# A gated delta rule in a fused layer kernel: decays spread by TensorE instead of by DMA, the preparatory stage reordered, the residual added in the projection, queries and keys scaled tile by tile

## The chip, the cores and the metric

The kernel is one program on 1 core of a Trainium2 chip. The time is the device time of that core in microseconds (us). Its engines run side by side, each with an instruction queue of its own: PE (TensorE, matrix products; its results go to PSUM), DVE (VectorE), ACT (ScalarE), POOL (GpSimd) and SP (SyncE, which here only issues DMAs). They wait for each other through semaphores. All other tiles lie in SBUF.

## The reference

The program is two layers of three blocks (attention, a second attention, a feed-forward block). Only the delta rule block of the second layer is touched. Cut to what matters:

```python
x = normalised output of the block before       # 8 sequences of 256 rows, 128 wide
q, k, v = (silu(conv4(normed @ W)) for W in (Wq, Wk, Wv))
beta = sigmoid(normed @ Wb)
g = -exp(A_log) * softplus(normed @ Wa + dt_bias)          # log of the decay, one per row and head
q, k = l2norm(q) * HK ** -0.5, l2norm(k)                   # 4 heads of 32
def _step(S, (q_t, k_t, v_t, g_t, b_t)):
    S = S * exp(g_t)
    v_eff = (v_t - k_t @ S) * b_t
    S = S + outer(k_t, v_eff)
    return S, q_t @ S
o = rmsnorm(scan(_step)) * norm_w * silu(normed @ Wg)
return x + o @ Wo
```

The kernel does not scan row by row. In a chunk of 128 rows it forms the matrix of decays between all pairs of rows, the products of keys with scaled keys and with queries, and the inverse of a unit lower triangular matrix, and carries the state from chunk to chunk.

## The kernel before

The 2048 rows are 16 tiles (n = 0 to 15) of 128 rows, two to a sequence (p = n // 2, c = n % 2). Each tile has 4 heads, and a tile's 4 matrices of 128 x 128 are one 128 x 512 operand. The program goes through blocks; between two blocks all engines meet at a barrier. Three blocks of the delta rule matter.

**The projection** (`delta_project_block`, L1624) makes q, k, v, the gate and the logits in 16 steps. PE multiplies, ACT copies, and DVE adds three taps of the convolution with a chain of three instructions a step (L1705), each reading two operands in SBUF. POOL only clears `padded`.

**The decay block** (`delta_decay_block`, L1712) computes, on small tiles, the decay of every row and head (`decay`, then turned to `aT`, 64 rows (tile, head) by 128 positions), the running product `pT`, `since`, and the reciprocal norms `rnorm`. POOL adds the residual (`g.x += g.xn`, L1761) and multiplies all of q by `rnorm` (L1764) and all of k by beta into `kb` (L1767). SP stores `aT` to DRAM (L1780).

**The rule block** (`delta_rule_block`, L1824) has two phases.

In the first phase, for each tile: SP loads the tile's four rows of decays from DRAM, broadcast to 128 partitions (`load_spread`, three buffers); DVE runs a scan over it (`scan`, L2252), which gives `DT`, the decays between pairs of rows; PE transposes the q, k, kb tiles (`turn`, L2026), ACT keeps them (`keep_turned`, L2178), PE multiplies them (`products_of`, L2038) into `ps_g`, and DVE multiplies these by `DT` into `LT` (L2260) and `AT` (L2261; for c = 0 it also scales k, L2264). `products_of(n)` waits for both multiplies of tile n - 1. SP stores `LT` to DRAM and after each second tile reads the diagonal blocks of 32 x 32 back as `block_LT` (L1984). When tiles 0 to 7 have theirs, POOL and DVE invert these blocks together by elimination (L1937, L1939): POOL its left four columns, DVE the rest, after tile n = 10 (`MIDWAY`). The results go to DRAM and come back as `inverse` (M by SP, L1959; its transpose MT by ACT's queue, L2213). The blocks of tiles 8 to 15 are inverted later by POOL alone, while the second phase runs; SP stores them (L1964) and loads them for sequences 4 to 7.

In the second phase PE goes through 11 pipelined steps. Step q finishes the inverse of sequence q (`below`, L2050, `gain`, L2062 and L2065), beside the solution of sequence q - 1 and the output of those before. `below(q, FIRST, c)` waits for sequence q's `lower`, M and MT. SP's queue is written out by hand and runs in order: an instruction that waits holds all behind it.

Of the kernel before, what the change touches and what calls it, by code (L numbers as in the profile page):

```python
# [8 lines left out]
F32 = mybir.dt.float32  # L9
# [6 lines left out]
P = 128  # L16
# [1695 lines left out]
def delta_decay_block(nc, g, d):  # L1712

    with ExitStack() as ctx:
# [14 lines left out]
        rnorm = s.sb("rnorm", [P, 2, NT * DH_])  # L1730
        aT = s.sb("aT", [NH, P])
# [3 lines left out]
        (chain, abs_ready, exp_ready, rate_ready, exponent_ready, decay_ready, squared, summed2, norm_ready, rn_ready, turned, pT_ready, p_turned,  # L1735
         row_ready, row_out, beta_ready, rnorm_ready, k_ready, scaled) = map(s.sem, (
             "chain", "abs_ready", "exp_ready", "rate_ready", "exponent_ready", "decay_ready", "squared", "summed2", "norm_ready", "rn_ready", "turned",
             "pT_ready", "p_turned", "row_ready", "row_out", "beta_ready", "rnorm_ready", "k_ready", "scaled"))
# [4 lines left out]
        def _(act):  # L1743
# [4 lines left out]
            for m, src in enumerate((d.q, d.k)):  # L1748
                if m:
                    act.wait_ge(summed2, m)  # L1750
                nc.scalar.activation(square[:], src[:], ACT.Square).then_inc(squared, 1)
            nc.scalar.activation(d.beta[:], d.logits[:, :, 0:DH_], ACT.Sigmoid).then_inc(beta_ready, 1)
# [5 lines left out]
        @block.gpsimd  # L1758
        def _(pool):
            beta = d.beta[:].rearrange("p n h -> p (n h)").unsqueeze(2).to_broadcast([P, NH, HK_])  # L1760
# [4 lines left out]
            pool.wait_ge(k_ready, 1)  # L1765
            pool.wait_ge(beta_ready, 1)
            nc.gpsimd.tensor_tensor(by_head(d.kb[:]), by_head(d.k[:]), beta, ALU.mult).then_inc(scaled, 1)  # L1767
            pool.wait_ge(scaled, 2)
# [7 lines left out]

        @block.sync
        def _(sp):
            sp.wait_ge(row_ready, 1)
            sp.dma_start(g.decay_rows.rearrange("(a b) -> a b", b=P), aT[:]).then_inc(row_out, 16)  # L1780
            sp.wait_ge(row_out, 16)

        @block.vector
        def _(dve):
# [19 lines left out]
            for m in range(2):  # L1804
                dve.wait_ge(squared, m + 1)
                nc.vector.tensor_reduce(norm2[:, m, :], by_head(square[:]), AX, ALU.add).then_inc(summed2, 1)
            dve.wait_ge(summed2, 2)
            nc.vector.tensor_scalar(norm2[:], norm2[:], 1e-6, None, ALU.add).then_inc(norm_ready, 1)
            dve.wait_ge(rn_ready, 1)
            rsqrt_refined(link, nc, rnorm[:], root[:], norm2[:], newton[:])  # L1810
            nc.vector.tensor_scalar(rnorm[:, 0, :], rnorm[:, 0, :], float(HK_) ** -0.5, None, ALU.mult).then_inc(rnorm_ready, 1)
            nc.vector.tensor_tensor(by_head(d.k[:]), by_head(d.k[:]), rnorm[:, 1, :].unsqueeze(2).to_broadcast([P, NH, HK_]), ALU.mult).then_inc(k_ready, 1)
            dve.wait_ge(turned, 1)
            link(nc.vector.tensor_copy(aT[:], ps_a[0:NH, 0:P]))

# [748 lines left out]
```

## Time and profile before

| | us |
|---|---|
| median of 3 runs | 1344.39 |
| lowest, highest | 1341.03, 1347.25 |
| the profiled execution | 1344.76 |
| its span, first to last instruction | 1343.0 |
| PE busy | 917.5 (68%) |
| DVE busy | 769.3 (57%) |
| ACT busy | 509.4 (38%) |
| POOL busy | 406.5 (30%) |

The profiled execution lies 0.4 us from the median, and 1.8 us of it lie outside its span. The shares are means over stages with different limits, so what the change is worth is read from the delta rule's stretch, 948 to 1247 us in the span. Times below are us from the span's start.
### The profile page before, as it was taken

To read this page: it belongs to the slowest core of one execution; us is meant where nothing else is said; L and a number is where in the kernel's file an instruction comes from. 1 tells how busy PE (TensorE), PEld (TensorE's weight loads), DVE (VectorE), ACT (ScalarE), POOL (GpSimd) and SP (SyncE) were. 2 spreads that over 40 slices of the span, in tenths; PEclk is the share of its full clock that TensorE was granted. 3 is DMA by queue.
4 is the path that set the end of the run, shared out by engine and by line. 5 is a ranking of instruction groups with operands and counts; after the bars stand their busy time and mean duration, and the time that the engine had idled before them with its cause. 6 is when DMAs were issued, how large, how long until landed. Compare 5 with 4: busy or idle time off the path is not lost. (4 is left out here: it accounts for less than half of the span.)

```text
span 1343.0 us, 18522 instructions
## 1 busy us (share of the span) xinstructions
PE 917.5 (68%) x5933; PEld 724.0 (54%) x5933; DVE 769.3 (57%) x2038; ACT 509.4 (38%) x1264; POOL 406.5 (30%) x543
## 2 busy tenths in 40 slices
PE   3269999973975899888639666373834318998175
PEld 3137777862663577666517445252412218997154
DVE  6824333233436577656444656887786852555886
ACT  2145554520431566667414324241763211222132
POOL 3313222312642233222136210443013518200443
PEclk8669999985896999999759869696775559998598
DMA  2089900001120000000112100000003663530000
GB/s 71 0 292 132 123 9 1 1 17 29 44 60 6 1 1 1 1 1 1 32 40 46 54 1 0 0 1 0 1 0 105 159 141 99 134 88 1 0 9 24
DMA packets 102829, 58.02 MB, mean 43 GB/s; under 512 B 30224, under 2 KB 95888, under 8 KB 102608
## 3 DMA queue, kind: packets, MB, share of 16 engines
q1 hardware_dynamic: 92464, 48.72, 17.0%
q0 software_dynamic: 2944, 6.04, 1.8%
q10 hardware_dynamic: 7328, 2.10, 0.7%
q8 instruction: 50, 0.82, 0.3%
q14 instruction: 43, 0.35, 0.1%
HBM read 35.89 MB, written 20.94 MB: 42 GB/s over the span
## 5 line engine op out<-in xcount | busy, mean ns | idle before, releaser
L1218 POOL TENSOR_TENSOR at_qkT<-at_part 128x512 f32<-128x512 f32 x48 | 60.9, 1269 | 143.6 <-DVE at_part L1285 143.6
L824 POOL TENSOR_SCALAR_AFFINE_SELECT cha_pr<-cha_pr 128x256 f32<-128x256 f32 x128 | 51.5, 410 | 150.0 <-ACT cha_pr L976 150.0
L1022 DVE RECIPROCAL cha_rden<-cha_ps_o 128x4 f32<-128x4 f32 x64 | 11.7, 183 | 141.4 <-PE cha_ps_o L892 141.4
L1313 DVE TENSOR_REDUCE at_negm<-at_ps_s 128x1 f32<-128x256 f32 (+1 forms) x144 | 45.8, 360 | 79.7 <-PE at_ps_s L1164 73.5
L1243 ACT ACTIVATE at_pr<-at_ps_s,at_negm 128x256 f32<-128x256 f32 (+1 forms) x144 | 60.1, 423 | 81.0 <-DVE at_negm L1313 58.3
L976 ACT ACTIVATE cha_pr<-cha_ps_s 128x384 f32<-128x384 f32 x128 | 58.8, 489 | 36.2 <-PE cha_ps_s L874 36.2
L1160 PE MATMUL at_ps_s<-at_qkT 128*128 128x256 f32 (+1 forms) x288 | 68.7, 349 | 0.0
L427 POOL DMA_INDIRECT moe_xs<-x_rows,m_source x46 | 44.3, 963 | 60.9 <-POOLq L69 47.5
L1187 PE MATMUL at_ps_o<-at_V,at_prT 128*128 128x128 f32 x448 | 61.8, 276 | 0.0
L518 ACT ACTIVATE moe_h<-moe_hb 128x512 f32<-128x512 f32 x46 | 29.0, 630 | 82.8 <-DVE moe_hb L549 82.8
L1254 ACT ACTIVATE at_pr<-at_pr,at_inv 128x256 f32<-128x256 f32 (+1 forms) x144 | 58.1, 457 | 0.1
L549 DVE TENSOR_TENSOR moe_hb<-moe_ps_h,early_b 128x512 f32<-128x512 f32 x46 | 31.8, 692 | 45.8 <-PE moe_ps_h L471 45.8
L436 POOL DMA_INDIRECT y_rows<-moe_ys,m_target x46 | 45.0, 979 | 41.7 <-DVE moe_ys L553 36.2
L890 PE MATMUL cha_ps_o<-cha_V,cha_pr 128*128 128x128 f32 x256 | 55.0, 297 | 2.0 <-DVE cha_o L1023 2.0
L209 POOL TENSOR_TENSOR ffln_rstd<-ffln_var_eps,all_neg_half 128x4 f32<-128x4 f32 x8 | 8.2, 1030 | 158.5 <-DVE ffln_var_eps L188 158.5
L1135 PE MATMUL at_ps_q<-all_xnT,early_w_qk 128*128 128x256 f32 x192 | 53.0, 406 | 4.3 <-DVE at_part L1285 4.2
L1146 PE MATMUL at_ps_v<-at_w_vo,all_xnT 128*128 128x512 f32 (+1 forms) x96 | 43.3, 535 | 18.2 <-ACT at_V L1228 10.7
L1187 PEld LDWEIGHTS at_ps_o<-at_V,at_prT 128*128 128x128 f32 x448 | 55.7, 192 | 0.1
L471 PE MATMUL moe_ps_h<-early_W,moe_xsT 128*128 x92 | 53.5, 671 | 2.0 <-DVE moe_xsT L543 1.8
L890 PEld LDWEIGHTS cha_ps_o<-cha_V,cha_pr 128*128 128x128 f32 x256 | 41.2, 195 | 17.2 <-issue 16.0
L891 PE MATMUL cha_ps_o<-cha_V,cha_pr 128*128 128x128 f32 x256 | 50.3, 279 | 0.0
L892 PE MATMUL cha_ps_o<-cha_V,cha_pr 128*128 128x128 f32 x256 | 50.1, 278 | 0.0
(430 smaller groups left out, 2673.6 us busy)
## 6 DMA issues: line engine op xcount, KB each, us to landing
inverse_planes<-all_zeros SPq DMA_DIRECT2D x1, 8256.0 KB, 73.1
dlr_inverse<-inverse_planes SPq DMA_DIRECT2D x26, 256.0 KB, 4.9
dlr_spread<-decay_rows SPq DMA_DIRECT2D x16, 256.0 KB, 4.0
lt_planes<-all_xnT SPq DMA_DIRECT2D x16, 256.0 KB, 2.9
dlr_lower<-lt_planes SPq DMA_DIRECT2D x16, 256.0 KB, 3.6
early_W<-in_L_ffn_W SPq DMA_DIRECT2D x1, 2048.0 KB, 10.8
early_b<-in_L_ffn_b SPq DMA_DIRECT2D x1, 2048.0 KB, 15.2
x_rows<-all_xn SPq DMA_DIRECT2D x8, 256.0 KB, 2.3
```

Of the source, the lines that this page charges most:

```text
L471: nc.tensor.matmul(ps_h[:, j % 2, :], lhsT=xsT[:, j // GROUP % 2, j % GROUP * P:(j % GROUP + 1) * P], rhs=g.W1[:, bass.ds(expert[j] * F_, ...
L824: nc.gpsimd.affine_select(out=diag, in_=diag, compare_op=ALU.is_ge, fill=0.0, base=0, pattern=[[0, 2], [1, P]], channel_multiplier=-1).the ...
L890: nc.tensor.matmul(out[:, 0], lhsT=p[:, 0:P], rhs=v[:, 0], start=True, stop=True)
L891: nc.tensor.matmul(out[:, 1], lhsT=p[:, P:T], rhs=v[:, 0], start=True, stop=False)
L892: nc.tensor.matmul(out[:, 1], lhsT=p[:, T:T + P], rhs=v[:, 1], start=False, stop=True).then_inc(summed, 1)
L976: nc.scalar.activation(pr[:, i % SR, :], ps_s[:, i % GR, 0:T + P], ACT.Exp).then_inc(expd, 1)
L1135: ins = nc.tensor.matmul(ps_q[:, i % 2, u % 2 * T:(u % 2 + 1) * T], lhsT=w.qk[:, u * D:(u + 1) * D], rhs=g.xnT[:, b * T:(b + 1) * T], star ...
L1160: ins = nc.tensor.matmul(out, lhsT=qkT[:, b % NBUF, h, j * P:(j + 1) * P], rhs=qkT[:, b % NBUF, k, 0:out.shape[1]], start=True, stop=not c ...
L1187: ins = nc.tensor.matmul(summed_into(i, j), lhsT=prT[:, i % 2, m * P:(m + 1) * P], rhs=V[:, b % NBUF, k, h * D:(h + 1) * D], start=(h == 0 ...
L1218: nc.gpsimd.tensor_tensor(qkT[:, b % NBUF, 2 * c:2 * c + u, :].rearrange("p u t -> p (u t)"), part[:, i % 2, 0, 0:u * T], part[:, i % 2, 1 ...
L1243: ins = nc.scalar.activation(pr[:, i % SOFT, span(j)], ps_s[:, i % 2, span(j)], ACT.Exp, bias=negm[:, i % SOFT, j:j + 1], accum_out=total[ ...
L1254: ins = nc.scalar.activation(pr[:, k, span(j)], pr[:, k, span(j)], ACT.Copy, scale=inv[:, k, j:j + 1])
```

## The change

- The residual is added by POOL in the projection block, in four pieces, after its memset.
- In the decay block the exponential of the decay stands on ACT ahead of the square of k; DVE turns and scans the decays between its two reductions; `since` comes before the reciprocal norms. The two multiplies on POOL and the store of `aT` are gone; `aT` and `rnorm` are kept for the next block.
- In the rule block PE spreads the decays: `spread_decays(n)` is four products of a column of the identity, broadcast, with `aT`, into `ps_h` and `ps_y` in turn. The scan reads PSUM. The loads of spreads are gone from SP's queue.
- POOL scales q and forms kb tile by tile at the start of the rule block, ahead of its memset, and `turn(n)` waits for tile n.
- The loads of M for sequences 0 to 2 move in SP's queue from behind the last tile to ahead of the store of tile 12.

```diff
 (delta_project_block, POOL)
+            for k in range(4):
+                tiles = slice(k * NT // 4, (k + 1) * NT // 4)
+                nc.gpsimd.tensor_tensor(g.x[:, tiles, :], g.x[:, tiles, :], g.xn[:, tiles, :], ALU.add)
 (delta_decay_block, ACT)
+            nc.scalar.activation(square[:], d.q[:], ACT.Square).then_inc(squared, 1)
+            act.wait_ge(exponent_ready, 1)
+            nc.scalar.activation(decay[:], poly[:], ACT.Exp, scale=-1.0).then_inc(decay_ready, 1)
+            act.wait_ge(summed2, 1)
+            nc.scalar.activation(square[:], d.k[:], ACT.Square).then_inc(squared, 1)
+            nc.scalar.activation(d.beta[:], d.logits[:, :, 0:DH_], ACT.Sigmoid)
             act.wait_ge(norm_ready, 1)
             nc.scalar.activation(root[:], norm2[:], ACT.Sqrt).then_inc(rn_ready, 1)
-            act.wait_ge(exponent_ready, 1)
-            nc.scalar.activation(decay[:], poly[:], ACT.Exp, scale=-1.0).then_inc(decay_ready, 1)
 (delta_decay_block, POOL and SP)
-            nc.gpsimd.tensor_tensor(g.x[:], g.x[:], g.xn[:], ALU.add)
-            pool.wait_ge(rnorm_ready, 1)
-            nc.gpsimd.tensor_tensor(by_head(d.q[:]), by_head(d.q[:]), rnorm[:, 0, :].unsqueeze(2).to_broadcast([P, NH, HK_]), ALU.mult).then_inc(scaled, 1)
-            nc.gpsimd.tensor_tensor(by_head(d.kb[:]), by_head(d.k[:]), beta, ALU.mult).then_inc(scaled, 1)
-            pool.wait_ge(scaled, 2)
-            sp.dma_start(g.decay_rows.rearrange("(a b) -> a b", b=P), aT[:]).then_inc(row_out, 16)
 (delta_rule_block, SP)
-                sp.dma_start(spread[:, n % SPREADS, :], rows.broadcast_to([P, W])).then_inc(spread_in[n % SPREADS], 16)
+                if n == MIDWAY + 2:
+                    for k in range(RING):
+                        sp.wait_ge(blocks_out[k], 32)
+                        load_inverse(k, 0)
-                if n + SPREADS < 2 * SEQS:
-                    load_spread(n + SPREADS)
 (delta_rule_block, POOL)
+            for n in range(2 * SEQS):
+                q, k, kb = (m[:, n, :].rearrange("p (h k) -> p h k", h=DH_) for m in (d.q, d.k, d.kb))
+                nc.gpsimd.tensor_tensor(q, q, d.rnorm[:, 0, n * DH_:(n + 1) * DH_].unsqueeze(2).to_broadcast([P, DH_, HK_]), ALU.mult).then_inc(q_scaled, 1)
+                nc.gpsimd.tensor_tensor(kb, k, d.beta[:, n, :].unsqueeze(2).to_broadcast([P, DH_, HK_]), ALU.mult).then_inc(kb_made, 1)
 (delta_rule_block, PE)
+                pe.wait_ge(q_scaled, n + 1)
+                pe.wait_ge(kb_made, n + 1)
+            def spread_decays(n):
+                if n >= 2:
+                    pe.wait_ge(scanned, n - 1)
+                for h in range(DH_):
+                    row = n * DH_ + h
+                    ins = nc.tensor.matmul(spread[n % 2][:, h * P:(h + 1) * P], lhsT=g.ident[0:NT * DH_, row:row + 1].to_broadcast([NT * DH_, P]),
+                                           rhs=d.aT[:], start=True, stop=True)
+                ins.then_inc(spread_made, 1)
 (delta_rule_block, DVE)
-                nc.vector.tensor_tensor_scan(flat(DT[:, n % DTS]), spread[:, n % SPREADS, :], d.ident4[:], 0.0, ALU.mult, ALU.add).then_inc(scanned, 1)
+                nc.vector.tensor_tensor_scan(flat(DT[:, n % DTS]), spread[n % 2][:], d.ident4[:], 0.0, ALU.mult, ALU.add).then_inc(scanned, 1)
```

PE's queue at the start of the rule block before (`ps_t` takes the transposes, `ps_g` the products):

```order
L2026 MATMUL dlr_ps_t<-all_ident,dl_q 128x128
L2026 MATMUL dlr_ps_t<-all_ident,dl_k 128x128
L2026 MATMUL dlr_ps_t<-all_ident,dl_kb 128x128
L2026 MATMUL dlr_ps_t<-all_ident,dl_q 128x128
L2026 MATMUL dlr_ps_t<-all_ident,dl_k 128x128
L2026 MATMUL dlr_ps_t<-all_ident,dl_kb 128x128
L2038 MATMUL dlr_ps_g<-dlr_T_first 128x128 x8
```

and in the changed kernel:

```order
L2116 MATMUL dlr_ps_h<-dl_aT,all_ident 128x128 x4
L2003 MATMUL dlr_ps_t<-all_ident,dl_q 128x128
L2003 MATMUL dlr_ps_t<-all_ident,dl_k 128x128
L2003 MATMUL dlr_ps_t<-all_ident,dl_kb 128x128
L2116 MATMUL dlr_ps_y<-dl_aT,all_ident 128x128 x4
L2003 MATMUL dlr_ps_t<-all_ident,dl_q 128x128
L2003 MATMUL dlr_ps_t<-all_ident,dl_k 128x128
L2003 MATMUL dlr_ps_t<-all_ident,dl_kb 128x128
L2015 MATMUL dlr_ps_g<-dlr_T_first 128x128 x8
```

Four products a tile stand ahead of that tile's three transposes, in the queue on which the products of the tile before also wait.

SP's queue before, from the first tile after the elimination to the first loads of M (L1964 stores the inverted blocks, L1977 stores `LT`):

```order
L1964 DMA inverse_planes<-all_xn 32x32x32 x4
L1977 DMA lt_planes<-all_xnT 128x4x128
L1948 DMA dlr_spread<-decay_rows 128x512
L1984 DMA dlr_block_LT<-lt_planes 32x32x32
L1977 DMA lt_planes<-all_xnT 128x4x128
L1948 DMA dlr_spread<-decay_rows 128x512
L1977 DMA lt_planes<-all_xnT 128x4x128
L1984 DMA dlr_block_LT<-lt_planes 32x32x32
L1977 DMA lt_planes<-all_xnT 128x4x128 x2
L1984 DMA dlr_block_LT<-lt_planes 32x32x32
L1959 DMA dlr_inverse<-inverse_planes 128x4x128 x6
```

and in the changed kernel:

```order
L1937 DMA inverse_planes<-all_xn 32x32x32 x4
L1952 DMA lt_planes<-all_xnT 128x4x128
L1957 DMA dlr_block_LT<-lt_planes 32x32x32
L1932 DMA dlr_inverse<-inverse_planes 128x4x128 x6
L1952 DMA lt_planes<-all_xnT 128x4x128 x2
L1957 DMA dlr_block_LT<-lt_planes 32x32x32
L1952 DMA lt_planes<-all_xnT 128x4x128 x2
L1957 DMA dlr_block_LT<-lt_planes 32x32x32
```

The six loads of M now stand ahead of the stores of tiles 12 to 15 and of the last two loads of `block_LT`.

## Rows read from the trace of the kernel before

**Rows 1.** Windows: stretch, length, busy PE, PEld, DVE, ACT, POOL, clock, DMA share, GB/s.

```profile
956.00:990.00 34.00, 26.31 (x112) 14.47 (x110) 30.78 (x44) 28.06 (x71) 0.11 (x1) 0.97 0.00 1
...
1022.00:1060.00 38.00, 22.38 (x210) 15.83 (x206) 29.48 (x41) 16.99 (x60) 5.34 (x13) 0.50 0.69 173
...
1111.00:1225.00 114.00, 112.97 (x959) 111.53 (x959) 51.16 (x121) 28.64 (x80) 33.55 (x62) 0.98 0.34 91
```

**Rows 2.** Tile `conv`: minimum/median/maximum ns, first and last start.

```profile
L1705 DVE SCALAR_TENSOR_TENSOR dlp_conv<-dlp_padded,all_d_taps,dlp_conv x48: 746/752/753, 951.6 to 986.9; 128x512 f32<-128x512 f32 x48
```

**Rows 3.** Timeline of the projection, the decay block and the rule block's start.

```profile
948.11 0.96 POOL L1642 MEMSET dlp_padded<- 128x1036 f32 x1 [3.36 <-POOLq L69]
...
989.86 1.28 ACT L1745 ACT_TABLE_LOAD   x1 [0.73 <-PEq L69]
989.89 4.49 POOL L1761 TENSOR_TENSOR all_x<-all_x,all_xn 128x2048 f32<-128x2048 f32 x1 [40.82 <-POOLq L69]
989.90 4.56 DVE L1788 TENSOR_TENSOR dld_z<-dl_logits,all_d_dt_bias 128x64 f32<-128x64 f32 x1 [2.22 <-PEq L69]
...
994.98 0.26 ACT L1747 ACTIVATE dld_u<-dld_az 128x64 f32<-128x64 f32 x1 [3.62 <-DVE dld_az L1790]
...
1008.80 2.28 DVE L1812 TENSOR_TENSOR dl_k<-dl_k,dld_rnorm 128x2048 f32<-128x2048 f32 x1
...
1011.31 3.54 DVE L1816 TENSOR_TENSOR_SCAN dld_pT<-dld_aT,all_ones 64x128 f32<-64x128 f32 x1
1014.54 3.75 POOL L1767 TENSOR_TENSOR dl_kb<-dl_k,dl_beta 128x2048 f32<-128x2048 f32 x1
...
1019.56 0.95 POOL L2012 MEMSET all_xn<- 128x1024 f32 x1 [1.27 <-POOLq L69]
```

**Rows 4.** Tile `DT`: durations in ns, and what its engine waited for (us, times).

```profile
L2252 DVE TENSOR_TENSOR_SCAN dlr_DT<-dlr_spread,all_d_ident x16: 1198/1225/1226, 1023.0 to 1100.7; 128x512 f32<-128x512 f32 x16
L2260 DVE TENSOR_TENSOR all_xnT<-dlr_ps_g,dlr_DT x16: 664/667/692, 1025.3 to 1104.6; 128x512 f32<-128x512 f32 x16
...
  DMA dlr_spread<-decay_rows: 26.9, 10
```

**Rows 5.** Timeline, DVE and POOL at tile 10 and round the elimination.

```profile
1053.72 0.27 POOL L1937 TENSOR_TENSOR dlr_outer<-dlr_block_LT,all_xn 128x31 f32<-128x31 f32 x1 [31.78 <-DMA dlr_block_LT<-lt_planes]
...
1056.97 1.29 POOL L1937 TENSOR_TENSOR dlr_outer<-dlr_block_LT,all_xn 128x108 f32<-128x108 f32 x1
...
1058.01 0.67 DVE L2260 TENSOR_TENSOR all_xnT<-dlr_ps_g,dlr_DT 128x512 f32<-128x512 f32 x1
...
1058.82 0.36 POOL L1937 TENSOR_TENSOR dlr_outer<-dlr_block_LT,all_xn 128x104 f32<-128x104 f32 x1
...
1060.75 0.27 DVE L1937 TENSOR_TENSOR dlr_outer<-dlr_block_LT,all_xn 128x27 f32<-128x27 f32 x1
...
1080.66 0.92 DVE L1940 COPY all_xn<-all_xn 128x896 f32<-128x896 f32 x1
```

**Rows 6.** Timeline of PE, products of a tile and the first `below`.

```profile
1035.66 1.24 PE L2038 MATMUL dlr_ps_g<-dlr_T_first 32*128 32x128 f32 x16 [0.86 <-DVE dlr_AT L2261]
...
1111.55 3.39 PE L2050 MATMUL dlr_ps_g<-dlr_inverse,dlr_lower 128*128 128x128 f32 x16 [7.08 <-DMA dlr_inverse<-inverse_planes]
```

**Rows 7.** Timeline of SP's queue after the elimination.

```profile
1090.76 0.31 SPq L1984 DMA_DIRECT2D dlr_block_LT<-lt_planes  x1
...
1108.40 3.88 SPq L1959 DMA_DIRECT2D dlr_inverse<-inverse_planes  x6
```

**Rows 8.** Tile `inverse`: landing times of its DMAs.

```profile
DMA to landing us min/median/max: 3.0/5.1/9.3
```

**Rows 9.** Timeline, POOL's second elimination and what follows it.

```profile
1110.63 0.24 POOL L1937 TENSOR_TENSOR dlr_outer<-dlr_block_LT,all_xn 128x31 f32<-128x31 f32 x1 [18.26 <-DMA dlr_block_LT<-lt_planes]
...
1156.94 2.15 SPq L1959 DMA_DIRECT2D dlr_inverse<-inverse_planes  x4
...
1163.82 2.00 PE L2050 MATMUL dlr_ps_g<-dlr_inverse,dlr_lower 128*128 128x128 f32 x16
```

More of the change, by code:

```diff
@@ L1734, in delta_decay_block @@
         ps_p = s.ps("ps_p", [P, 512])
[L1735 to L1738, printed above, removed]
+        (chain, abs_ready, exp_ready, rate_ready, exponent_ready, decay_ready, squared, summed2, norm_ready, rn_ready, turned, pT_ready,
+         p_turned) = map(s.sem, ("chain", "abs_ready", "exp_ready", "rate_ready", "exponent_ready", "decay_ready", "squared", "summed2", "norm_ready", "rn_ready", "turned", "pT_ready", "p_turned"))
         block = ctx.enter_context(nc.Block())
@@ L1803, in _ @@
             nc.vector.tensor_tensor(poly[:], poly[:], rate[:].unsqueeze(1).to_broadcast([P, NT, DH_]), ALU.mult).then_inc(exponent_ready, 1)
[L1804 to L1812, printed above, removed]
+            dve.wait_ge(squared, 1)
+            nc.vector.tensor_reduce(norm2[:, 0, :], by_head(square[:]), AX, ALU.add).then_inc(summed2, 1)
             dve.wait_ge(turned, 1)
@@ L1816, in _ @@
             nc.vector.tensor_tensor_scan(pT[:], aT[:], g.ones[0:NH, :], 1.0, ALU.mult, ALU.mult).then_inc(pT_ready, 1)
+            dve.wait_ge(squared, 2)
+            nc.vector.tensor_reduce(norm2[:, 1, :], by_head(square[:]), AX, ALU.add).then_inc(summed2, 1)
+            dve.wait_ge(summed2, 2)
+            nc.vector.tensor_scalar(norm2[:], norm2[:], 1e-6, None, ALU.add).then_inc(norm_ready, 1)
             dve.wait_ge(pT_ready, 1)
-            nc.vector.memset(aT[:, 0:1], 0.0).then_inc(row_ready, 1)
+            nc.vector.memset(aT[:, 0:1], 0.0)
             dve.wait_ge(p_turned, 1)
             nc.vector.tensor_copy(d.since[:].rearrange("p n h -> p (n h)"), ps_p[:, 0:NH])
+            dve.wait_ge(rn_ready, 1)
+            rsqrt_refined(link, nc, rnorm[:], root[:], norm2[:], newton[:])
+            nc.vector.tensor_scalar(rnorm[:, 0, :], rnorm[:, 0, :], float(HK_) ** -0.5, None, ALU.mult)
+            nc.vector.tensor_tensor(by_head(d.k[:]), by_head(d.k[:]), rnorm[:, 1, :].unsqueeze(2).to_broadcast([P, NH, HK_]), ALU.mult)
 def delta_rule_block(nc, g, d):
@@ L1841, in delta_rule_block @@
         T3_second = s.sb("T3_second", [P, SEQS, 3, P])
-        SPREADS = 3
-        spread = s.sb("spread", [P, SPREADS, W])
         DTS, LTS = 2, 4
@@ L1877, in delta_rule_block @@
         ps_y = s.ps("ps_y", [P, 512])
+        spread = (ps_h, ps_y)
         ps_x = ps_g[:, 0:2, :]
@@ L1887, in delta_rule_block @@
              "gated", "out_turned", "out_stored", "out_made", "added", "weighted"))
-        spread_in = [s.sem(f"spread_in{k}") for k in range(SPREADS)]
+        spread_made, q_scaled, kb_made = map(s.sem, ("spread_made", "q_scaled", "kb_made"))
         lt_out = [s.sem(f"lt_out{n}") for n in range(2 * SEQS)]
@@ L1964, in blocks_away @@
                 sp.dma_start(diagonals(g.inverse_planes, inverse_plane(p, k, 0), 2 * DH_), blocks[at:at + SB]).then_inc(blocks_out[p], 16)
-            for n in range(SPREADS):
-                load_spread(n)
             for n in range(2 * SEQS):
                 p, c = divmod(n, 2)
+                if n == MIDWAY + 2:
+                    for k in range(RING):
+                        sp.wait_ge(blocks_out[k], 32)
+                        load_inverse(k, 0)
                 if n == MIDWAY + 1:
@@ L1987, in _ @@
                             load_lower(early)
-            for p in range(BATCH):
-                if p >= RING:
-                    load_lower(p)
+            for p in range(RING, BATCH):
+                load_lower(p)
                 sp.wait_ge(blocks_out[p], 32)
                 load_inverse(p, 0)
-                if p >= RING:
-                    load_inverse(p, 1)
+                load_inverse(p, 1)
             sp.wait_ge(left_ready, 2)
```

30 lines of the change are left out of this document (8 added, 22 removed).

## The prediction

> **What bounds the kernel now.** I read the windows by stage first, then the timeline of the delta rule, then the tiles. In the projection DVE is busy 30.78 of 34 us [rows 1], with 48 chained instructions of 0.752 us from 951.6 to 987.7 [rows 2]: DVE bounds it. In the decay block the reader is to follow two chains [rows 3]: DVE's first instruction, on 64 columns, takes 4.56 us beside POOL's 4.49, so it stood still while POOL added; and after the reciprocal norms POOL works last, to 1014.54 + 3.75 = 1018.29, and the rule block starts 1.27 later. In its first phase the multiply into `LT` goes from 1025.28 for tile 0 (5.72 after the block's start) to 1058.01 for tile 10, so 3.27 us a tile [rows 3 to 5], and DVE waited 26.9 us for spreads in ten places [rows 4]. The elimination runs on DVE from 1060.75 to 1081.58 [rows 5]; I call this end e. In the second phase PE is busy 112.97 of 114 us [rows 1]. But one thing in it doesn't come from PE: sequence 4 needs the blocks that POOL inverts from 1110.63 on; their loads are issued at 1156.94, and PE starts sequence 4 at 1163.82 without a gap [rows 9]. With the median landing of 5.1 [rows 8] they were there some 1 to 2 us before they were needed. So POOL's second batch is hidden only just.
>
> **The change part by part**, against the profiled execution's own 1344.76.
>
> 1. *Residual in the projection.* 2048 columns took 4.49 [rows 3], so about 4.5 us in four pieces, from the memset's end at 949.07. DVE's chain starts at 951.6 and is then never idle, with two SBUF inputs each, like the add. 2.5 us of the adds are free, and what is left, 2.1, holds DVE up and with it the block. Bounds: 0 (POOL gives way for good), 4.5. I take 2.1, since DVE's first row of the decay block shows it waiting for the whole of a POOL instruction. **+2.1.**
>
> 2. *Decay block.* Without the add, DVE's first three small instructions are done in 0.7 us; then ACT's table load and a small activation (1.28 + 0.23) come last, and ACT's `u` starts 1.5 after the block's start instead of 994.98 - 989.86 = 5.1 [rows 3]. All behind it on DVE and ACT comes 3.6 earlier: the exponential of the decay falls into ACT's wait for the first reduction, and DVE's turn and scan into the wait for the square of k, 2 us wide. The scan took 3.54 only because POOL held it [rows 3]; alone it is well below 1 us by its 128 columns against 1.22 for 512 [rows 4]. If it took all of 3.54, 1.8 would stick out. So DVE's multiply of k ends at 1011.08 - 3.6 = 1007.5, and nothing comes after it: POOL's end at 1018.29 is replaced. **-10.8.** The store of `aT` and the last table load lay beside this.
>
> 3. *Start of the rule block.* Before, `LT` of tile 0 came 5.72 after it, behind a DMA. Now PE has two spreads, two transposes and the products ahead of it. A 128 x 128 product at the low clock is 3.39 / 8 = 0.42 us [rows 6], a spread 1.7; transposes about 0.64 a tile. Sum: 2 x 1.7 + 2 x 0.64 + 1.24 + 0.2 = 6.1, or 5.2 if the clock rises on the way; POOL's pair for a tile is about 2 x 3.75 / 16 = 0.5, up to 0.9 with fixed cost, and leads. Taken: 5.7. **0** (-0.5 to +0.4).
>
> 4. *The loop to tile 10.* DVE alone needs 1.22 + 0.61 + 0.61 (starts of successive instructions, less than the 0.67 of each) and 0.4 for the scaling of k at every second tile: 2.83 and 2.50, mean 2.67. The ring from DVE's last multiply over PE's products is 0.14 + 1.24 + 0.18 + 0.61 + 0.68 = 2.85 at the low clock, 2.2 at the full one. PE's own queue is 1.17 + 1.7 + 0.64 and gaps = 3.7 at the low clock, and about 2.0 at the full. At the low clock PE would thus never be idle. It was at 0.50 with 22.38 of 38 us busy, but at 0.97 in the projection with 26.31 of 34, and rose soon after 1111.55, when it began to work without gaps [rows 1]. So I expect the high level, and DVE as the bound: 26.7 for ten tiles instead of 32.7. **-6.0** (+4.3 at the low level throughout).
>
> 5. *Elimination.* Same work. POOL's head start shrinks with the pace from 7.0 to about 4.1. Against that, a scan whose input lies in PSUM should not hold POOL: POOL's row of 1.29 stood beside a scan from SBUF, its 0.36 beside a multiply from PSUM [rows 5]. If it holds POOL all the same, that is 0.9 twice. The Trainium skill, *SBUF — State Buffer*, section "Who interferes with whom", says that a DVE instruction with at most one SBUF input doesn't contend with POOL; by it the 0.9s are nothing, as I have it. **+0.3.**
> So e comes 2.1 - 10.8 + 0 - 6.0 + 0.3 = 14.4 earlier, at 1067.2.
>
> 6. *From e to sequence 4.* The first phase's rest gets much shorter, since no scan waits for a spread (two of the longest waits were here), and M is loaded early: PE could start the second phase about 15 after e instead of 30. But that is hidden: sequence 4 then waits for POOL. What counts is when the last `block_LT` lands, 1110.63 - 1081.58 = 29.1 after e before. Now SP issues M's six loads once `block_LT` of sequence 5 has gone, 9.2 after e as before [rows 7], and only then the stores of tiles 12 to 15, which all wait behind these loads. Low: 9.2 + 3.9 + two rounds of store and reload at 3 and 2.6 = 23. High: the six loads double in issue time against MT's loads and the store lands after 9.3 [rows 8]: 35. Taken 27, since MT's loads are under way too. From POOL's start to sequence 4: between 46.3 + 5.1 = 51.4 and 53.2 [rows 9], plus 1.3 for DVE's gating multiplies, which now fall into POOL's batch: 53.3. Sum 80.3 after e, where it was 82.2. **-1.9.**
>
> 7. *PE's stop.* PE arrives at sequence 4 some 12 us early and stands. It then starts at the low clock again. In 1111 to 1225 the mean was 0.98: about 4.6 us at half speed, so 2.3 lost. **+2.2.** Behind it the steps are as before.
>
> Sum: -14.4 - 1.9 + 2.2 = -14.1: 1344.8 - 14.1 = 1330.7, say **1331**.
>
> **The rivals.**
>
> *A, as summed,* 1331, with 1325 to 1337 as its own range. Chance 0.50.
>
> *B, the clock stays low in the loop.* PE's queue then sets 3.7 a tile: +10.3 and +0.4 at the start, 1341. For it: the products use 32 rows each, and this phase was at 0.50 throughout. Against it: PE would be busy all the time, which it nowhere is for long at 0.50. The Trainium skill, *TensorE: Matmul & The Clock Gate*, "Part 4: PE-mode transpose", says that the full clock doesn't engage for transposes; a quarter of the loop's PE time is transposes, so by that rule B is likelier. The projection, transposes included, was at 0.97, but no row has them apart. Chance 0.17.
>
> *C, M's loads delay the last blocks.* POOL starts 35 after e: +8, 1339. Chance 0.12.
>
> *D, the better end of the DMA sum:* POOL starts at 23 and the restart costs less, 1326. Chance 0.12.
>
> *E, slower.* The spread's products are dearer than any I price: if at the low clock each pays its load in full beside its stream (0.42 + 0.42), a tile costs PE 1.17 + 3.4 + 0.64 = 5.2, ten tiles 52 instead of 26.7: 1356. It decides from 4.1 us a tile. Against it: the like products at 1111.55 have new weights each and still take 0.42. Chance 0.05. The rest, 0.04, is what I don't see.
>
> **How the numbers follow.** Likeliest is A, 1331. B and C reach to 1341, D to 1326 with its tail below; 1323 to 1342 leaves out E, the tail of D and the unseen. A measurement can tell about 0.5%, 6.7 us, from no change, so "faster" is below 1337.7: A, D, and a third of B and C (clock low for a part of the loop): 0.70. Within 0.5%: 0.22. Slower: 0.08.
>
> **What would show it.** The add's pieces at 949 to 955, and the last `conv` some 2 later. DVE's last multiply ending 17.6 after the decay block's start. A clock near 1.00 between tiles 2 and 10 and 2.6 to 2.9 a tile (B: 3.7 at 0.50). POOL's second batch starting about 27 after e (C: 35). PE idle some 12 us before sequence 4: if it isn't, step 6 is wrong, and the gain is larger than 20. What would make all of it wrong is a new wait in the first phase, on POOL's tiles or on the stores of `LT`.

## The result, and the profile after

| | us |
|---|---|
| before, median of 12 runs | 1343.59 (1340.5 to 1347.25) |
| changed, median of 12 runs | 1346.76 (1344.32 to 1355.05) |
| ratio, 95% interval | 1.0033 (1.0017 to 1.0049) |
| changed, the profiled execution | 1348.48, span 1346.7 |

The change gave nothing: a third of a per cent is lost, less than this measurement was said to tell from no change, and 16 us lie between the forecast and the median. First the windows of the changed kernel: stretch, length, busy time of PE, PEld, DVE, ACT and POOL, clock, DMA share, GB/s.

```profile
956.00:990.00 34.00, 27.25 (x113) 14.90 (x112) 31.90 (x45) 28.14 (x71) 0.00 (x0) 0.97 0.00 1
1012.00:1060.00 48.00, 47.43 (x312) 38.10 (x311) 33.20 (x41) 17.26 (x60) 18.78 (x49) 0.50 0.30 76
1111.00:1225.00 114.00, 98.45 (x827) 96.99 (x826) 47.69 (x111) 23.47 (x66) 35.39 (x63) 0.93 0.32 80
1165.00:1172.00 7.00, 7.00 (x47) 7.00 (x48) 0.42 (x1) 1.98 (x6) 0.00 (x0) 0.73 0.75 223
```

The second line is the one to stop at. In the first phase PE was 59% busy before [rows 1]; now it has work in 47.43 of 48 us, and the granted clock is 0.50 (1.2 GHz) throughout. The third shows 15.5 us in the second phase in which PE has nothing to do, where it was full before. The timeline of the changed kernel in the order of the program:

```profile
948.68 5.38 POOL L1645 TENSOR_TENSOR all_x<-all_x,all_xn 128x512 f32<-128x512 f32 x4
...
991.49 1.28 ACT L1746 ACT_TABLE_LOAD   x1 [0.72 <-PEq L69]
...
1006.68 2.28 DVE L1802 TENSOR_TENSOR dl_k<-dl_k,dl_rnorm 128x2048 f32<-128x2048 f32 x1
1010.17 0.40 POOL L1981 TENSOR_TENSOR dl_q<-dl_q,dl_rnorm 128x128 f32<-128x128 f32 x1 [56.11 <-POOLq L69]
...
1017.28 0.69 DVE L2250 TENSOR_TENSOR all_xnT<-dlr_ps_g,dlr_DT 128x512 f32<-128x512 f32 x1 [0.96 <-PE dlr_ps_g L2015]
...
1018.49 3.30 DVE L2254 TENSOR_TENSOR dl_k<-dl_k,dlr_DT 128x128 f32<-128x128 f32 x1
...
1033.63 2.07 PE L2116 MATMUL dlr_ps_h<-dl_aT,all_ident 64*128 64x128 f32 x8
...
1033.90 0.69 DVE L2250 TENSOR_TENSOR all_xnT<-dlr_ps_g,dlr_DT 128x512 f32<-128x512 f32 x1 [0.94 <-PE dlr_ps_g L2015]
1036.46 1.24 PE L2015 MATMUL dlr_ps_g<-dlr_T_second 32*128 32x128 f32 x16
...
1037.90 0.69 DVE L2250 TENSOR_TENSOR all_xnT<-dlr_ps_g,dlr_DT 128x512 f32<-128x512 f32 x1 [0.94 <-PE dlr_ps_g L2015]
...
1080.27 0.93 DVE L1919 COPY all_xn<-all_xn 128x896 f32<-128x896 f32 x1
...
1112.36 0.24 POOL L1916 TENSOR_TENSOR dlr_outer<-dlr_block_LT,all_xn 128x31 f32<-128x31 f32 x1 [20.34 <-DMA dlr_block_LT<-lt_planes]
...
1164.88 3.78 PE L2027 MATMUL dlr_ps_g<-dlr_inverse,dlr_lower 128*128 128x128 f32 x16 [15.55 <-DMA dlr_inverse<-inverse_planes]
```

From them a ledger of the two executions, each term the difference of two starts, after less before [rows 3 to 5, 9]. The end e of the elimination is read here, and in all kernels below, from the start of the next multiply into `LT` (tile 11), which lies within 0.1 us of it:

| stretch | before | after | difference | forecast |
|---|---|---|---|---|
| up to the projection's memset | 948.1 | 947.8 | -0.4 | 0 |
| memset to the decay block | 41.8 | 43.7 | +2.0 | +2.1 |
| decay block | 29.7 | 18.7 | -11.0 | -10.8 |
| rule block to `LT` of tile 0 | 5.7 | 7.1 | +1.4 | 0 |
| tiles 0 to 10 | 32.7 | 40.6 | +7.9 | -6.0 |
| to the end of the elimination, e | 23.5 | 23.2 | -0.3 | +0.3 |
| e to POOL's second batch | 29.1 | 31.2 | +2.1 | -2.1 |
| second batch to the last gate (PE's wait for it at 1243.26 before, 1247.44 after) | 132.6 | 135.1 | +2.5 | +2.3 |
| the rest | 101.5 | 101.0 | -0.5 | 0 |

So 9.4 us are won before the rule block, and 9.3 are lost again in it up to tile 10; behind e it gets worse, not better. The last three rows are of use for all that follows: in every kernel run here the last gate comes 132.5 to 139.4 us after POOL's second batch starts, and the end 101.0 to 102.5 after that. Each kernel is therefore read by two distances: tile 0 to tile 10, and e to the second batch.

### The profile page after: what moved, and what is told of

It reads as the page before. It is cut to its first block and busy times, and to the rows that moved or that the text cites. A ratio compares the mean times of both kernels' runs of the same rounds, so it can differ in the third digit from the quotient of the medians.

```text
span 1346.7 us, 18805 instructions
## 1 busy us (share of the span) xinstructions
PE 953.9 (71%) x6061; PEld 755.8 (56%) x6061; DVE 768.2 (57%) x2038; ACT 507.3 (38%) x1262; POOL 409.7 (30%) x576
## 5 line engine op out<-in xcount | busy, mean ns | idle before, releaser
L890 PE MATMUL cha_ps_o<-cha_V,cha_pr 128*128 128x128 f32 x256 | 55.0, 297 | 2.0 <-DVE cha_o L1023 2.0
L1469 PE MATMUL ff_ps_g<-all_wguT,ff_xqT 128*128 128x352 f32 x64 | 29.6, 548 | 29.3 <-DVE ff_h L1593 20.0
L891 PE MATMUL cha_ps_o<-cha_V,cha_pr 128*128 128x128 f32 x256 | 50.3, 279 | 0.0
## 6 DMA issues: line engine op xcount, KB each, us to landing
inverse_planes<-all_zeros SPq DMA_DIRECT2D x1, 8256.0 KB, 66.9
```

The lines of the kernel that those rows point to most:

```text
L890: nc.tensor.matmul(out[:, 0], lhsT=p[:, 0:P], rhs=v[:, 0], start=True, stop=True)
L891: nc.tensor.matmul(out[:, 1], lhsT=p[:, P:T], rhs=v[:, 0], start=True, stop=False)
```

## The experiments

The theories, by the numbers that the expectations use: (1) the four f32 products of a tile make PE the bound of the first phase, (1a) since the clock did not rise; (3) M's six early loads hold back the last tiles' stores; and, found on the way, (4) POOL's row of scalings holds a DVE instruction. The rivals were that DVE's and POOL's own chain sets the pace, or that the residual in the projection is what is lost. The kernel before was run again beside each group of experiments: 1343.33, 1344.70 and 1344.65 us. So one or two us between kernels of different groups say little, and the ratios, each against its own group's runs of the kernel before, are the better measure. In the expectations the "values" that GpSimd scales are `kb`, the keys times beta.

**Spreading over 128 rows.** Rows 64 to 127 are zeros, cleared by one more memset on DVE in the decay block.

```diff
-                    ins = nc.tensor.matmul(spread[n % 2][:, h * P:(h + 1) * P], lhsT=g.ident[0:NT * DH_, row:row + 1].to_broadcast([NT * DH_, P]),
-                                           rhs=d.aT[:], start=True, stop=True)
+                    ins = nc.tensor.matmul(spread[n % 2][:, h * P:(h + 1) * P], lhsT=g.ident[:, row:row + 1].to_broadcast([P, P]),
+                                           rhs=d.aT_all[:], start=True, stop=True)
```

> The change as it is, but the four spreading products of a tile run over all 128 rows (64 rows of decays and 64 rows of zeros) where they ran over 64. Nothing else differs. The trace of the changed kernel shows TensorE without idle time in the first phase of the rule and the granted clock at 0.50 there. Theory 1a (the clock stays at 1.2 GHz since the products use half of the rows): the clock now rises within the phase, the 2.0 us of a tile's four products halve, a tile's step falls from 4.0 us to between 3.0 and 3.3, the tenth tile of products comes some 7 to 10 us earlier and the time falls to about 1337 to 1340. Rival (the rows do not matter, the clock follows something else, or the step is not TensorE's): the clock stays at 0.50 and the time is that of the changed kernel, 1346.8 within 1.

Measured: 1337.36 us, ratio 0.9962 (0.9946 to 0.9978). A window in its first phase, and a tile's spread:

```profile
1024.00:1044.00 20.00, 17.37 (x200) 14.71 (x199) 18.50 (x27) 10.19 (x36) 0.47 (x2) 0.93 0.48 120
```
```profile
1010.53 1.92 PE L2116 MATMUL dlr_ps_y<-dl_aT,all_ident 128*128 128x128 f32 x8
...
1031.91 1.16 PE L2116 MATMUL dlr_ps_y<-dl_aT,all_ident 128*128 128x128 f32 x8
```

The clock rises, the spread takes 1.16 us where it took 2.07, tiles 0 to 10 take 31.6 us for 40.6, and the time is 9.4 below that of the changed kernel. The rows by themselves save nothing: ahead of the rise a spread takes 1.92 to 2.05. Adding rows of zeros, work that gives nothing, makes the kernel faster by way of the clock. The transposes, which hold PE for 0.83 of a tile's 4.0 us in the changed kernel, are the same in both.

**Bf16 spreading.** The decay is split into two bf16 numbers, one below the other on 128 rows; one bf16 column picks both.

```diff
+            link(nc.vector.tensor_copy(d.aT_parts[0:NH, :], aT[:]))
+            nc.vector.tensor_tensor(d.aT_parts[NH:P, :], aT[:], d.aT_parts[0:NH, :], ALU.subtract)
+            nc.vector.tensor_tensor(d.pick[:], g.ident_b[:, 0:NH], g.ident_b[:, NH:P], ALU.add)
...
+                    ins = nc.tensor.matmul(spread[n % 2][:, h * P:(h + 1) * P], lhsT=d.pick[:, row:row + 1].to_broadcast([P, P]),
+                                           rhs=d.aT_parts[:], start=True, stop=True)
```

> The change as it is, but each decay is split into two bf16 numbers stacked on 128 rows, and a bf16 column that picks both halves spreads them: bf16 products in one pass in place of f32 products. Two small VectorE copies are added ahead of the rule, about 0.3 us. Theory 1 (TensorE at 1.2 GHz sets the step of the first phase, by the 2.0 us of the four f32 products): the products fall to about a quarter, 0.5 us a tile, the step from 4.0 us to about 2.9, where VectorE or GpSimd is next; ten tiles give 7 to 11 us, and the time falls to about 1336 to 1340. Rival (the step is set by VectorE's and GpSimd's chain, or by waits for PSUM buffers, and TensorE is only as long as it is waited for): the step stays within 0.4 us of 4.0 and the time above 1343.

Measured: 1335.97 us, ratio 0.9941 (0.9919 to 0.9964).

```profile
1024.00:1044.00 20.00, 15.42 (x154) 11.88 (x154) 18.48 (x25) 8.50 (x30) 1.31 (x2) 0.50 0.43 110
```
```profile
1032.87 0.61 PE L2119 MATMUL dlr_ps_h<-dl_aT_parts,dl_pick 128*128 128x128 bf16 x4
```

Here the clock stays at 0.50, and the pace is 2.85 a tile, since PE's queue has room now. So it is PE's time a tile that counted; the clock is one way to shorten it and fewer passes another. From tile 0 to tile 1 the two kernels take 7.0 and 8.7 us, which the expectations did not have; more on that below.

**M's loads back at their old place.**

```diff
-                if n == MIDWAY + 2:
-                    for k in range(RING):
-                        sp.wait_ge(blocks_out[k], 32)
-                        load_inverse(k, 0)
...
-            for p in range(RING, BATCH):
-                load_lower(p)
+            for p in range(BATCH):
+                if p >= RING:
+                    load_lower(p)
```

> The change as it is, but the six loads of inverted blocks stand in SyncE's queue where the kernel before has them, behind the loads of the last blocks to invert. Theory 3 (the six loads, 5.4 us to land, hold back the storing and reloading of the last blocks, by which GpSimd's second batch starts 31.2 us after the first elimination where the kernel before has 29.1): the second batch starts some 2 us earlier and the time falls by about 2 us, to 1344.8. Rival (the start of the second batch is set by something else, such as the store of its last block): no change, 1346.8. A second rival: the loads now come too late for TensorE's first sequences of the second phase and the time is up to 2 us longer.

Measured: 1339.32 us, ratio 0.9974 (0.9956 to 0.9992), so some 7 less than the changed kernel and not 2. SP's queue of the changed kernel, and of this one, then this one's second batch on POOL and the start of its second phase on PE:

```profile
1090.24 0.30 SPq L1957 DMA_DIRECT2D dlr_block_LT<-lt_planes  x1
1090.59 5.38 SPq L1932 DMA_DIRECT2D dlr_inverse<-inverse_planes  x6
1096.00 2.85 SPq L1952 DMA_DIRECT2D lt_planes<-all_xnT  x2
1105.74 0.32 SPq L1957 DMA_DIRECT2D dlr_block_LT<-lt_planes  x1
1106.11 1.11 SPq L1952 DMA_DIRECT2D lt_planes<-all_xnT  x2
1109.66 0.32 SPq L1957 DMA_DIRECT2D dlr_block_LT<-lt_planes  x1
```
```profile
1088.25 0.30 SPq L1953 DMA_DIRECT2D dlr_block_LT<-lt_planes  x1
1088.60 1.12 SPq L1948 DMA_DIRECT2D lt_planes<-all_xnT  x2
1093.68 0.32 SPq L1953 DMA_DIRECT2D dlr_block_LT<-lt_planes  x1
1094.05 1.12 SPq L1948 DMA_DIRECT2D lt_planes<-all_xnT  x2
1099.63 0.32 SPq L1953 DMA_DIRECT2D dlr_block_LT<-lt_planes  x1
1099.99 3.45 SPq L1932 DMA_DIRECT2D dlr_inverse<-inverse_planes  x6
```
```profile
1102.15 0.24 POOL L1916 TENSOR_TENSOR dlr_outer<-dlr_block_LT,all_xn 128x31 f32<-128x31 f32 x1 [12.19 <-DMA dlr_block_LT<-lt_planes]
...
1103.26 3.11 PE L2025 MATMUL dlr_ps_g<-dlr_inverse,dlr_lower 128*128 128x128 f32 x13 [10.44 <-DMA dlr_inverse<-inverse_planes]
```

All up to e is the same (tiles 0 to 10 take 40.6 in both), and POOL's second batch starts 22.9 after e in place of 31.2: 8.3 us. The loads take 5.4 us of SP's queue (their issue; the expectation called it their landing), and from the two stores behind them to the reload it is 9.7 us where it is 5.1 without; 2.0 come back in the next round (3.6 for 5.6). Counted from e, the loads now go out 11.2 later, and PE waits 10.4 us for them ahead of the second phase, but then has no stop at sequence 4. It starts the phase at 1103.26, 1.1 behind POOL's second batch, as it does in the kernel before (1111.55, 0.9 behind): the last reload and M's loads are neighbours in SP's queue, and both chains start with them and reach sequence 4 nearly together: from the second batch to the last gate it is 135.2 us here and 135.1 in the changed kernel. Loading M earlier only moves PE's wait from the start of the phase to its middle.

**Spreading by DMA, all the rest of the change kept,** and the same with M's loads back. The decays go through DRAM as before, out of the reordered decay block.

```diff
-                nc.vector.tensor_tensor_scan(flat(DT[:, n % DTS]), spread[n % 2][:], d.ident4[:], 0.0, ALU.mult, ALU.add).then_inc(scanned, 1)
+                nc.vector.tensor_tensor_scan(flat(DT[:, n % DTS]), spread[:, n % SPREADS, :], d.ident4[:], 0.0, ALU.mult, ALU.add).then_inc(scanned, 1)
...
+            for n in range(SPREADS):
+                load_spread(n)
```

> All of the change but its first part: the decays are again stored to HBM and spread by DMA, as in the kernel before; the residual in the projection, the order of the preparatory stage, the scaling by tile and the early loads of inverted blocks stay. The decay block gets its store back, about 2.5 to 3 us, and the first tile its load. Theory 1 (the other parts give what they were forecast to give, and the loss lies in the spreading by TensorE): the decay block is still some 7 to 8 us shorter than before, the loop returns to 3.3 us a tile, the first elimination ends 4 to 7 us earlier than in the kernel before, and the time is 1337 to 1342. Rival 2 (the scaling by tile and GpSimd's additions cost in the loop what the decay block saves): the loop stays above 3.8 us a tile, and the time is 1344 to 1348.

> The kernel that spreads by DMA with all other parts of the change (1342.7 us; its GpSimd starts the second batch 33.6 us after the first elimination), with the six loads of inverted blocks back at their old place. Theory 3 as it now stands (the six early loads hold back the last blocks to invert, 8.3 us in the pair of runs with TensorE's spreading): the second batch starts 4 to 8 us earlier and the time falls to 1335 to 1339. Rival (with the loads of the spread decays in the same queue, those set the last tiles and the early loads cost little): within 1.5 us of 1342.7.

Measured: 1342.68 us, ratio 0.9992 (0.9967 to 1.0018), just above what was expected, from runs between 1335 and 1350; with the loads back 1336.70, ratio 0.9938 (0.992 to 0.9956). Tiles 0 to 10 take 33.8 and 32.2 us: the loop's loss lies in the spreading by PE and not in POOL's scaling by tile. From e to the second batch it is 33.5 and 28.8; SP's queue of the first shows the six loads at their dearest:

```profile
1081.37 8.03 SPq L1946 DMA_DIRECT2D dlr_inverse<-inverse_planes  x6
```

Against the kernel before, the second of them is the change without its two losing parts, and gains 8. Its 28.8 against 22.9 with PE's spreading shows what that is good for: the tiles behind e no longer wait for spreads. That gain is real, and the six loads had buried it.

**The two cures together:** bf16 spreading and late loads.

> The bf16 spreading (1336.0 us, first elimination 9 us earlier than in the changed kernel) and the late loads (1339.3 us, second batch 8.3 us closer to the first elimination) together. If the two causes are separate (theory 1 shortens the stretch to the first elimination, theory 3 the stretch behind it), the gains add: the first elimination ends at the time of the bf16 kernel, the second batch starts 23 to 25 us behind it in place of 29, and the time is 1329 to 1332. Rival (what stands between the batches now is VectorE's own last tiles and not the queue, or TensorE's work of the first four sequences becomes the bound): 1333 to 1336.

Measured: 1330.07 us, ratio 0.9883 (0.9865 to 0.9902). The gains nearly add, 16.7 us for 10.8 and 7.4: 34.3 us for the ten tiles, 25.4 from e to the second batch.

**The residual out of the projection,** in the changed kernel and in the one with both cures: the four additions stand behind POOL's scalings in the rule block.

```diff
 (delta_project_block, POOL)
-            for k in range(4):
-                tiles = slice(k * NT // 4, (k + 1) * NT // 4)
-                nc.gpsimd.tensor_tensor(g.x[:, tiles, :], g.x[:, tiles, :], g.xn[:, tiles, :], ALU.add)
 (delta_rule_block, POOL, ahead of the memset)
+            for k in range(4):
+                tiles = slice(k * NT // 4, (k + 1) * NT // 4)
+                nc.gpsimd.tensor_tensor(g.x[:, tiles, :], g.x[:, tiles, :], g.xn[:, tiles, :], ALU.add).then_inc(residual, 1)
```

> The changed kernel with the residual additions alone moved into the rule's block. If the projection's 2.0 us carry through to the end: 1344.8. If they are taken back by VectorE's first tiles beside the longer work of GpSimd: 1346.8 within 0.7.

> Bf16 spreading, late loads, and GpSimd's four residual additions moved out of the projection into the rule's block, behind its scaling of queries and values and ahead of its first memset. If the additions cost the projection what the ledger of the two traces says (2.0 us between the projection's start and the decay block's), the time is 2 us below that of bf16 spreading with late loads, 1327 to 1330. Rival (in the rule's block the additions run beside VectorE's first tiles and hold those by as much): equal to that kernel within 1.

Measured: 1348.93 us, ratio 1.0041 (1.002 to 1.0061), and 1333.14 us, ratio 0.9899 (0.988 to 0.9918). The medians lie 2 and 3 above those with the additions in the projection, but the intervals overlap, so it is shown only that the expected 2 us did not come. From the memset to `LT` of tile 0 they are 2.1 and 2.5 us shorter, as the ledger had it, and tiles 0 to 10 take 4.9 us more in each. What takes it is DVE's scaling of tile 0's keys, first of the changed kernel with the additions late, with POOL's memset behind its row, then of the other:

```profile
1013.34 8.18 DVE L2256 TENSOR_TENSOR dl_k<-dl_k,dlr_DT 128x128 f32<-128x128 f32 x1
...
1021.43 0.95 POOL L1989 MEMSET all_xn<- 128x1024 f32 x1
```
```profile
1012.09 11.13 DVE L2257 TENSOR_TENSOR dl_k<-dl_k,dlr_DT 128x128 f32<-128x128 f32 x1
```

The same instruction takes 0.28 at the other even tiles. In both it ends as POOL's row of instructions ends (POOL's memset begins at 1021.43 and at 1023.13). In the changed kernel itself it took 3.30 and ended at 1021.79, POOL's memset there being at 1021.57. It is not work but a wait, charged to the instruction.

The row alone is not enough for it. In the kernel that spreads by DMA, DVE's same instruction beside the same row of POOL's:

```profile
1014.94 0.31 DVE L2259 TENSOR_TENSOR dl_k<-dl_k,dlr_DT 128x128 f32<-128x128 f32 x1
1015.06 0.45 POOL L2000 TENSOR_TENSOR dl_kb<-dl_k,dl_beta 128x128 f32<-128x128 f32 x1
```

POOL's row goes on to 1024.01 there. In both kernels with DMA spreading DVE gets in between two of POOL's instructions, and beside its scans, which read SBUF there, single ones of POOL's take 1.31 to 1.35 us. What decides whether it gets in is not shown by any run.

**POOL's scalings paced,** which is the test of that: four tiles at once, then three each time DVE has scaled the keys of an even tile.

```diff
             for n in range(2 * SEQS):
+                if n in (4, 7, 10, 13):
+                    pool.wait_ge(kd_ready, (n - 1) // 3)
```

> The changed kernel with GpSimd's 32 scalings of queries and values paced: four tiles ahead at once, then three tiles each time VectorE has scaled the keys of an even tile. Nothing else differs. In the trace of the changed kernel VectorE's scaling of tile 0's keys (0.28 us elsewhere) lasts 3.30 us and ends just where GpSimd's row of scalings ends; where the residual additions follow them it lasts 8.18 us. Theory 4 (VectorE's operation with both inputs in SBUF cannot start while GpSimd's run back to back): the scaling takes 0.3 us, the second tile of products comes 2.8 to 3.0 us behind the first and not 5.7, the first elimination ends 2.9 us earlier, and the time falls by 2 to 3 us, to 1344 to 1345. Rival (the long row is another thing, such as a wait of the profile's own, or the tile waits for TensorE's products, 4.0 us apart): the second tile of products comes 4.0 us behind the first, gain 1.7 us or less, time 1345 to 1347.

Measured: 1347.23 us, ratio 1.0014 (1.0003 to 1.0026), within the noise of the changed kernel and above what the theory expected.

```profile
1024.00:1044.00 20.00, 20.00 (x139) 16.10 (x135) 13.16 (x18) 7.19 (x27) 6.40 (x18) 0.50 0.36 87
```
```profile
1017.63 0.28 DVE L2256 TENSOR_TENSOR dl_k<-dl_k,dlr_DT 128x128 f32<-128x128 f32 x1
```

Theory and rival are both right in half. The wait is gone, 3.30 to 0.28; but tile 1 comes 4.0 behind tile 0, as all others, since PE sets the pace: it is busy in 20.00 of 20 us. Where PE does not, the wait should count in full:

> Bf16 spreading and late loads (1330.1 us; its second tile of products comes 8.7 us behind the first) with GpSimd's scalings paced. Theory 4: the step falls to 2.9 us, the first elimination ends 5.8 us earlier and the time is 1324 to 1326. Rival: within 2 us of 1330.1.

Measured: 1327.02 us, ratio 0.9857 (0.9835 to 0.9879), 3 us less than without the pacing and one above the expectation. Ten tiles take 28.4 us for 34.3, the whole that was expected; the median gives back 3.1 of it, and the profiled execution 6.1 (1327.70 for 1333.80). These two medians are of four runs each, and spread over four to five us, so the difference of the distances is the better reading.

**All of it:** the same with one addition of the residual behind each paced group, and once with the 128 rows in f32 in place of bf16.

```diff
+                if n in (6, 9, 12, 15):
+                    tiles = slice((n // 3 - 2) * NT // 4, (n // 3 - 1) * NT // 4)
+                    nc.gpsimd.tensor_tensor(g.x[:, tiles, :], g.x[:, tiles, :], g.xn[:, tiles, :], ALU.add).then_inc(residual, 1)
```

> The kernel before this one with GpSimd's four residual additions moved out of the projection, one behind each paced group of scalings. With the row of scalings broken up, the 2 us that the additions cost the projection are kept: 1322 to 1324. Rival (an addition of 1.3 us beside VectorE's tiles holds a scaling of keys each time): equal to the kernel before it, 1324 to 1326.

> As the kernel before this one, but with f32 spreading over 128 rows in place of bf16. In the run with 128 rows the granted clock was 0.87 in the first phase and the tiles came 2.63 us apart, against 0.54 and 2.85 us with bf16. If the clock rises here too, fifteen tiles give 2 to 3 us more: 1320 to 1322. If it does not, the products take 2.0 us a tile again, the tiles come 4.0 us apart, and the time is 1333 to 1336.

Measured: 1322.73 us, ratio 0.9837 (0.9814 to 0.9859), and 1323.33 us, ratio 0.9846 (0.9823 to 0.9869). These beat the kernel before by 21 to 22 us and the changed one by 23 to 24. The same window of the two:

```profile
1024.00:1044.00 20.00, 13.71 (x132) 10.11 (x126) 18.27 (x32) 7.43 (x27) 14.52 (x35) 0.50 0.59 155
```
```profile
1024.00:1044.00 20.00, 14.67 (x189) 12.33 (x181) 19.13 (x29) 9.43 (x34) 15.56 (x35) 1.00 0.58 145
```

PE is about as busy in both, and has twice the clock in the second. Tiles 0 to 10 take 28.2 and 27.0 us: DVE is the bound in both, so the clock is worth only 1.2 there. The f32 spreads lose more than that ahead of tile 0, where the clock is still low: from the memset to `LT` of tile 0 it is 66.8 us for 64.6. The 1320 to 1322 that were expected did not come, and the medians can't tell the two apart. The residual now stays cheap: the distance from the memset to tile 0 falls from 66.9 to 64.6 with the pace kept.

## Why the prediction was wrong

**The projection (step 1)** was right in its total, +2.0 for +2.1, and not in its parts. The additions take 5.38 us for 4.5 and lie beside the conv chain for 2.8, and the chain, from its first start to its last end, is only 1.6 longer (37.7 for 36.1). DVE's and POOL's instructions took turns there; the longest of each took 1.67 for 0.75 and 1.72 for 1.26. Late additions show the 2.1 from the other side.

**The decay block (step 2)** was right: -11.0 for -10.8. DVE's multiply of k ends 17.5 after the block's start (1006.68 + 2.28 - 991.49), where 17.6 was foretold.

**The start of the rule block (step 3)** missed by 1.4. A spread was put at 1.7 from four products of 0.42 us; at the low clock it takes 2.07 and holds PE for 2.0, and two of them stand ahead of the first products of keys and queries: 0.6. A tile's transposes hold PE for 0.83 in place of 0.64, which is 0.4 for two. The last 0.4 is that 5.7 was taken where the step's own sum for the low clock was 6.1.

**The loop (step 4)** is the step that failed, by 13.9 us, most of the distance to the measured time. Its working had two ends, DVE's 2.67 a tile at the high clock and PE's 3.7 at the low, and it took the first, because PE would be without gaps and had the high clock in other stretches when busy. The runs show that this inference does not hold. PE was busy 20.00 of 20 us and had 0.50; it was busy 14.67 of 20 and had 1.00. What PE does in the changed kernel and in the one with 128 rows differs only in the rows of the spread's operands, and that moved it from 0.50 to 0.93. Why these operands leave the clock low stays open: bf16 operands on 128 rows had 0.50 too. The end that was taken was itself well priced: with the high clock and the pacing, ten tiles take 27.0 us for the 26.7 foretold. The row that would have warned stood in the prediction, under rival B: this phase's products use 32 rows each, and it had 0.50 throughout. It was given 0.17. Even B was too cheap: 3.7 a tile for a measured 4.0, of which the products have 1.17, the spread 2.0 and the transposes 0.83. Of the 13.9, 10.3 are B's clock, 3.0 the dearer tile and 0.6 the held scaling of tile 0's keys (below).

Rival B leaned on a rule of the Trainium skill, *TensorE: Matmul & The Clock Gate*, "Part 4: PE-mode transpose", that the full clock doesn't engage for transposes. The trace of the 128-row kernel does not agree: its first phase has the same transposes, and where the clock is high they start 0.11 us apart, in place of 0.21 at the low one. So they run at the full clock and don't hold it down here; B came true, but the transposes did not decide it.

**The elimination (step 5)** came out near, -0.3 for +0.3, but on a premise that did not hold: POOL's head start was to shrink from 7.0 to 4.1 us with faster tiles, and with tiles 4.0 apart it grew to 9.4. Where the tiles are fast, in the kernel with 128 rows, the stretch is 0.4 longer than before. The other half of the step was right: no row of POOL's shows the 0.9 beside a scan from PSUM. The same section of the Trainium skill, *SBUF — State Buffer*, "Who interferes with whom", has the other half that the prediction passed over: a DVE instruction with two SBUF inputs contends with a GpSimd instruction that reads SBUF, and the one that was issued second blocks. The scaling of tile 0's keys is one. The trace agrees, and goes further: it was held not for one instruction of POOL's, which start 0.36 us apart, but for a whole row of them, up to 11.13 us; with DMA spreading it was not held (0.31). The prediction looked at POOL's pairs as something PE waits for (step 3), never as something beside which DVE works. It held DVE for 3.0 us in the first tile, which PE's own 4.0 a tile mostly covers in the changed kernel (with the pacing ten tiles take 40.0 us for 40.6), and cost 5.9 where PE is out of the way.

**From e to sequence 4 (step 6)** had the mechanism right, the loads of M ahead of the last stores, and rival C named it; its size was taken at 27 between 23 and 35, and it is 31.2. Without the loads it is 22.9, so they cost 8.3. The low end counted the loads at 3.9 of issue, for 5.4, and nothing for what they do to the stores behind them, which took 9.7 us to be down for 5.1; its terms as written also add up to 24.3 and not 23. The high end had that, and the value taken lay too near the low one. What the working didn't ask is what the late loads of the kernel before cost: nothing that shows, as the run without the early ones has the same way from the second batch to the last gate.

**PE's stop (step 7)** was right in kind: a stop of 15.55 for "some 12", and the clock 0.73 in the 7 us behind it. The way from the second batch to the last gate grew by 2.5 for a forecast of 2.3. In the other kernels with a stop at sequence 4 the same way is 132.5 to 139.4, so this term is not sharper than some us.

So of the 17.8 between the ledger's +3.7 and the forecast's -14.1, 13.9 are the loop, 4.2 the loads (31.2 for 27) and 1.4 the start; all else comes to -1.7. The two mistakes were both on the list of rivals, each as if it came alone: B and C together, 10 and 8 us on 1331, would have given 1349, which no case had.

## What to carry to other kernels

An engine that is given work until it has no gap, as PE here with 20.00 of 20 us, has become the bound; before counting on TensorE's clock to rise, look for a stretch of the same shapes at the high clock, and if there is none, cost the stretch at the low one. A load that nobody waits for must not stand in an in-order queue ahead of a store that somebody does. If the trace shows an instruction of VectorE with two SBUF inputs far longer than its like, beside a row of small SBUF instructions of GpSimd, break the row up by a wait each few.

## What the runs showed of the hardware

- The granted clock, window 1012 to 1058: 0.50 with f32 spreads on 64 rows (PE busy 46.00 of 46 us in the paced kernel, 45.43 in the changed one); 0.87 and 0.86 with the same products on 128 rows, once without and once with all the other cures (PE busy 28.59 and 24.53); 0.54 and 0.53 with bf16 spreads on 128 rows (30.13 and 22.99). What in the work the clock goes by isn't settled by these.
- At the low clock four f32 spreading products take 2.07 us on 64 rows and 1.92 to 2.05 on 128; at the high one 1.16 on 128.
- A DVE instruction of 0.28 us with both inputs in SBUF took 3.30, 8.18 and 11.13 us beside POOL instructions of 128 and 512 columns that follow each other without gaps, and ended each time within 0.3 us of the end of their row. In the two kernels that spread by DMA it took 0.31 beside the same row. POOL's own 128-column instructions were not longer beside the held one (0.40 each).
- Six loads of 256 KB took 3.3 to 8.0 us of SP's queue to issue by what else was in flight.
